# Two graph layers over 8192 nodes: twelve row sums of layer 0 transposed by VectorE and DMA, with changes to the first and last microseconds

## The diff under test

For rows 3 to 14 of layer 0, VectorE transposes each 32x32 square of the row's sum; four DMAs write the squares to memory, 32 floats at a time, so that each lands where it belongs, and one DMA reads the result back. The later steps of these rows move by three to four jobs. At the start the gate's input comes by ScalarE's queue, the gate's arithmetic and a table load move behind row 0, two blocks of x load ahead of the first tile, and block 1 is projected before the first job's matmuls. In the last row the two halves share the variance, root and reciprocal steps.

```diff
-WARM = 4, 2, 2
+BLOCKS_FIRST = 2
+WARM = 4, 4
...
+MOVED_ROWS = range(3, BLOCKS - 1)
+SQUARE = 32
+SQUARES = P // SQUARE
+ACT_STEPS["moved"] = {3: "partial", 8: "scale", 11: "std", 14: "x1 hi"}
+DVE_STEPS["moved"] = {2: "turn squares", 7: "inverse", 8: "y", 9: "stats a", 10: "stats b", 11: "rstd", 12: "norm a",
+                      13: "norm b", 14: "x1 lo"}
+SQUARES_OUT = 2 + RING + 1
+SQUARES_BACK = SQUARES_OUT + 2
+def kind(r):
+    return "moved" if r in MOVED_ROWS else ROWS[r][0]
+def turned_before(r):
+    return sum(1 for q in range(r) if q not in MOVED_ROWS)
+def moved_before(r):
+    return sum(1 for q in range(r) if q in MOVED_ROWS)
...
+        squares = nc.dram_tensor("squares", (len(MOVED_ROWS), BLOCK, FEAT), F32).ap()
+        moved_v = partial_in[:, :].rearrange("p (s f) -> p s f", s=SUBS)
... SyncE: the start, and in the loop over p behind the load of tile p
-            sp.dma_start(x_cols[:, 0, :], xT[:, 0:BLOCK]).then_inc(x_in[0], 16)
+            for t in range(BLOCKS_FIRST):
+                sp.dma_start(x_cols[:, t, :], xT[:, t * BLOCK:(t + 1) * BLOCK]).then_inc(x_in[t], 16)
...
+                for r in MOVED_ROWS:
+                    n = moved_before(r)
+                    if p == ROW_END[r] + SQUARES_OUT:
+                        sp.wait_ge(squares_made, n + 1)
+                        for i in range(SQUARES):
+                            feats = slice(i * SQUARE, (i + 1) * SQUARE)
+                            sp.dma_start(squares[n, :, feats].rearrange("(j a) f -> a j f", a=SQUARE),
+                                         sumT[feats, :].rearrange("a (j f) -> a j f", f=SQUARE)).then_inc(squares_out, 16)
+                    if p == ROW_END[r] + SQUARES_BACK:
+                        sp.wait_ge(squares_out, 16 * SQUARES * (n + 1))
+                        sp.wait_ge(part_made, r)
+                        sp.dma_start(moved_v, squares[n, :, :].rearrange("(s p) f -> p s f", p=P)).then_inc(squares_back, 16)
... ScalarE
+            act.dma_start(w_sb[:, :], w_nodes).then_inc(w_in, 16)
             act.wait_ge(w_in, 16)
             nc.scalar.activation(gate[:, :], w_sb[:, :], ACT.Sigmoid).then_inc(gate_made, 1)
-            nc.scalar.preload_act_table(ACT.Sqrt)
...
+                    if p == ROW_END[0]:
+                        nc.scalar.preload_act_table(ACT.Sqrt)
... VectorE
+                if step == "turn squares":
+                    dve.wait_ge(tile_used, ROW_END[r])
+                    dve.wait_ge(turned_made, turned_before(r))
+                    if moved_before(r):
+                        dve.wait_ge(squares_out, 16 * SQUARES * moved_before(r))
+                    nc.vector.transpose(sumT[:, :], acc[r % 2][:, :]).then_inc(squares_made, 1)
+                elif step == "inverse":
+                    if r in MOVED_ROWS:
+                        dve.wait_ge(squares_back, 16 * moved_before(r + 1))
...
             input_lo(0)
+            input_lo(1)
+            project_lo(0)
             dve.wait_ge(first_hi_made, 1)
             first_split(0).then_inc(first_lo_made, 1)
-            project_lo(0)
...
+                    if p == ROW_END[0]:
+                        gates()
... TensorE
             project(0)
-            warm(WARM[2])
+            project(1)
```

More of the change, by code:

```diff
@@ L96 @@
 }
-PE_STEPS = {0: {1: "turn"}, 1: {2: "turn"}}
+PE_STEPS = {0: {1: "turn"}, 1: {2: "turn"}, "moved": {}}
+MOVED_ROWS = range(3, BLOCKS - 1)
[12 more added lines that the diff above has]
+    return sum(1 for q in range(r) if q in MOVED_ROWS)
 TAIL = 13
@@ L108, in steps_due @@
 def steps_due(steps, p):
-    return [(r, steps[ROWS[r][0]][p + 1 - ROW_END[r]]) for r in range(LAST_ROW)
-            if p + 1 - ROW_END[r] in steps[ROWS[r][0]]]
+    return [(r, steps[kind(r)][p + 1 - ROW_END[r]]) for r in range(LAST_ROW) if p + 1 - ROW_END[r] in steps[kind(r)]]
 def graph_two_layers(nc, adj_tiles, xT, neigh_W, lin_WT, w_nodes, W_agg, partials, out):
@@ L211, in graph_two_layers @@
         half_stats = sem("half_stats")
[L212 to L215, removed]
         half_normed = sem("half_normed")
@@ L243, in graph_two_layers @@
         turned_made = sem("turned_made")
+        squares_made = sem("squares_made")
+        squares_out = sem("squares_out")
+        squares_back = sem("squares_back")
         part_made = sem("part_made")
@@ L284, in _ @@
                     sp.dma_start(raw(slot), adj_tiles[b * TILES + tile, :, :]).then_inc(tile_in[slot], 16)
-                for t in (1, 2) if p == 0 else (p + 2,):
-                    if t < TILES:
-                        sp.dma_start(x_cols[:, t, :], xT[:, t * BLOCK:(t + 1) * BLOCK]).then_inc(x_in[t], 16)
+                if p + 2 < TILES:
+                    t = p + 2
+                    sp.dma_start(x_cols[:, t, :], xT[:, t * BLOCK:(t + 1) * BLOCK]).then_inc(x_in[t], 16)
+                for r in MOVED_ROWS:
[10 more added lines that the diff above has]
+                        sp.dma_start(moved_v, squares[n, :, :].rearrange("(s p) f -> p s f", p=P)).then_inc(squares_back, 16)
                 if p == RING:
@@ L290, in _ @@
             last = LAYER1_ROWS[-1]
-            sp.wait_ge(half_normed, 1)
-            sp.dma_start(out[:, last * SUBS:last * SUBS + END_SUBS, :], stage[:, 0:END_SUBS, :]).then_inc(last_out_done, 16)
             sp.wait_ge(end_normed, 1)
@@ L299, in _ @@
         def _(pool):
-            pool.dma_start(w_sb[:, :], w_nodes).then_inc(w_in, 16)
             nc.gpsimd.memset(ident[:, :], 0.0).then_inc(ident_zero, 1)
@@ L316, in _ @@
                     pool.wait_ge(sum_added, i)
+                    if i == 1:
+                        pool.wait_ge(part_made, BLOCKS - 1)
                     pool.dma_start(partial_in[:, :], partials[b - FIRST_SHARING, :, :]).then_inc(partial_loaded, 16)
@@ L357, in finish @@
                     if r:
-                        act.wait_ge(turned_made, r)
+                        act.wait_ge(turned_made, turned_before(r))
+                    if moved_before(r):
+                        act.wait_ge(squares_out, 16 * SQUARES * moved_before(r))
                     nc.scalar.copy(sumT[:, :], acc[r % 2][:, :]).then_inc(sum_copied, 1)
@@ L369, in finish @@
                     for s in range(SUBS):
-                        done = nc.scalar.activation(part[:, s, 0:LAST], turned_v[:, s, 0:LAST], ACT.Copy,
+                        done = nc.scalar.activation(part[:, s, 0:LAST], (moved_v if r in MOVED_ROWS else turned_v)[:, s, 0:LAST], ACT.Copy,
                                                     scale=inv_deg[:, s:s + 1])
@@ L373, in finish @@
                 elif step in ("relu a", "relu b"):
-                    act.wait_ge(turned_made, r + 1)
+                    act.wait_ge(turned_made, turned_before(r + 1))
                     act.wait_ge(y_made, r)
@@ L408, in _ @@
             input_hi(0)
+            input_hi(1)
+            project_hi(0)
             first_cast(0).then_inc(first_hi_made, 1)
-            project_hi(0)
             first_cast(1).then_inc(hi_made, 1)
             residual(0)
-            input_hi(1)
             input_hi(2)
@@ L442, in _ @@
                 done.then_inc(half_relu, 1)
[L443 to L446, removed]
+            act.wait_ge(vare_made, BLOCKS)
+            nc.scalar.activation(std[:, :], vare[:, :], ACT.Sqrt).then_inc(std_made, 1)
             act.wait_ge(out_done, 16 * (BLOCKS - 1))
-            act.wait_ge(half_shift, 1)
+            act.wait_ge(shift_made, BLOCKS)
             for s in range(END_SUBS):
@@ L452, in _ @@
             done.then_inc(half_normed, 1)
+            act.wait_ge(half_normed, 1)
+            act.dma_start(out[:, last * SUBS:last * SUBS + END_SUBS, :], stage[:, 0:END_SUBS, :]).then_inc(last_out_done, 16)
         @block.vector
@@ L463, in _, with gates @@
                                     ALU.subtract).then_inc(first_w_lo_made, 1)
[L464 to L471, removed]
+            def gates():
+                dve.wait_ge(gate_made, 1)
+                nc.vector.tensor_scalar(keep[:, :], gate[:, :], -1.0, 2.0, ALU.mult, ALU.add).then_inc(kept_made, 1)
+                dve.wait_ge(kept_made, 1)
+                nc.vector.reciprocal(keep[:, :], keep[:, :]).then_inc(inv_kept_made, 1)
+                dve.wait_ge(inv_kept_made, 1)
+                nc.vector.tensor_tensor(gate[:, :], gate[:, :], keep[:, :], ALU.mult).then_inc(gate_scaled, 1)
+                nc.vector.scalar_tensor_tensor(out=eps_kept[:, :], in0=keep[:, :], scalar=EPS, in1=keep[:, :],
+                                               op0=ALU.mult, op1=ALU.mult)
             def input_lo(t):
@@ L487, in finish @@
                 nodes = slice(b * SUBS, (b + 1) * SUBS)
-                if step == "inverse":
-                    dve.wait_ge(turned_made, r + 1)
+                if step == "turn squares":
+                    dve.wait_ge(tile_used, ROW_END[r])
+                    dve.wait_ge(turned_made, turned_before(r))
+                    if moved_before(r):
```

(47 more changed lines are left out.)

## What the kernel has to compute

```python
# x (8192, 128), adj (8192, 8192), all float32
h = x @ neigh_W.T
deg = adj.sum(axis=1, keepdims=True) + 1.0
z = concatenate([x, adj @ h / deg], axis=-1) @ lin_W.T
x = layernorm(x + z)                               # layer 0
agg = relu(adj @ x @ W_agg)
s = sigmoid(w)[:, None]
x = layernorm(x + s * agg + (1.0 - s) * x)         # layer 1
```

## The kernel as it stood

| what | before |
|---|---|
| time, median (lowest, highest) | 1464.7 us (1464.32, 1465.52) |
| profiled execution: time, span | 1464.04 us, 1461.7 us |
| TensorE matmul busy | 1446.5 us (99%) |
| VectorE busy | 1044.6 us (71%) |
| ScalarE busy | 890.9 us (61%) |
| mean granted TensorE clock | 0.999 of full |
| DMA | 444.39 MB, mean 304 GB/s, 65483 packets |
| DMA share of 16 engines, 80 to 260 us | 0.91 |
| DMA share, 500 to 1030 us | 0.66 |

### Profiler output for the unedited kernel

How to read it: one execution, slowest core, us unless ns; L and a number is a source line. 1 busy time by engine, 2 the same in 40 slices (tenths; PEclk the granted TensorE clock), 3 DMA queues, 4 the chain that set the end, 5 groups by cost and what they waited for, 6 DMA issues and landing times.

```text
span 1461.7 us, 16452 instructions
## 1 busy us (share of the span) xinstructions
PE 1446.5 (99%) x6550; PEld 1202.7 (82%) x6550; DVE 1044.6 (71%) x758; ACT 890.9 (61%) x731; POOL 25.9 (2%) x56
## 2 busy tenths in 40 slices
PE   7999999999999999999999999999999999999998
PEld 6888888888888888888888888888888888888886
DVE  5888786686574655646464646445898989998998
ACT  6877676565464554535353535344778778777876
POOL 0000000000000000000000000000000000000000
PEclk9999999999999999999999999999999999999999
DMA  8889997797686866767575757567999999999990
GB/s 304 303 341 356 350 371 302 282 358 265 263 315 216 304 230 257 264 225 262 207 282 195 285 201 276 192 238 304 422 420 407 389 405 387 382 411 387 387 383 30
DMA packets 65483, 444.39 MB, mean 304 GB/s; under 512 B 7600, under 2 KB 8240, under 8 KB 13440
## 3 DMA queue, kind: packets, MB, share of 16 engines
q1 hardware_dynamic: 61632, 431.45, 77.2%
q0 software_dynamic: 3632, 11.83, 2.2%
q10 hardware_dynamic: 144, 0.07, 0.0%
HBM read 435.19 MB, written 8.13 MB: 303 GB/s over the span
## 4 chain that ended last, share of the span: by engine, by line
PE 98%; DVE 1%; ACT 1%; DMA 0%; issue 0%; ACTq 0%; DVEq 0%; POOLq 0%
PE acc L737 25%; PE acc L718 25%; PE acc L719 25%; PE h_ps L718 7%; PE h_ps L737 7%; PE h_ps L719 7%; PE h_ps L644 2%; PE turned L661 1%; DVE adj_lo L570 1%; PE turned L656 0%; DMA w_sb<-w_nodes 0%; ACT adj_hi L425 0%; PE acc L675 0%; ACT L329 0%; PE acc L678 0%
## 5 line engine op out<-in xcount | busy, mean ns | idle before, releaser
L570 DVE TENSOR_TENSOR adj_lo<-ring,adj_hi 128x2048 fp32r<-128x2048 f32 x303 | 693.8, 2290 | 365.2 <-ACT adj_hi L425 364.1
L425 ACT CAST adj_hi<-ring 128x2048 fp32r<-128x2048 f32 x303 | 580.2, 1915 | 473.8 <-PE h_ps L719 285.5
L718 PE MATMUL acc<-adj_hi,h 128*128 128x512 f32 x1020 | 398.7, 391 | 0.2 <-ACT adj_hi L425 0.2
L719 PE MATMUL acc<-adj_hi,h 128*128 128x512 f32 x1020 | 397.2, 389 | 0.0
L737 PE MATMUL acc<-adj_lo,h 128*128 128x512 f32 x1020 | 273.0, 389 | 0.3 <-DVE adj_lo L570 0.3
L570 DVE TENSOR_TENSOR adj_lo<-late_ring,adj_hi 128x2048 fp32r<-128x2048 f32 x103 | 235.8, 2289 | 33.3 <-ACT adj_hi L425 32.3
L425 ACT CAST adj_hi<-late_ring 128x2048 fp32r<-128x2048 f32 x103 | 197.2, 1915 | 64.4 <-PE acc L719 51.9
L718 PE MATMUL acc<-adj_hi,x_hi 128*128 128x512 f32 x604 | 236.4, 391 | 0.0
L719 PE MATMUL acc<-adj_hi,x_lo 128*128 128x512 f32 x604 | 235.1, 389 | 0.0
L737 PEld LDWEIGHTS acc<-adj_lo,h 128*128 128x128 f32 x1020 | 191.3, 188 | 40.9 <-DVE adj_lo L570 1.2
L718 PEld LDWEIGHTS acc<-adj_hi,h 128*128 128x128 f32 x1020 | 191.6, 188 | 39.6 <-issue 0.6
(11 more groups left out here) (92 smaller groups left out, 454.9 us busy)
## 6 DMA issues: line engine op xcount, KB each, us to landing
ring<-adj_tiles SPq DMA_DIRECT2D x303, 1024.0 KB, 5.6
late_ring<-adj_tiles SPq DMA_DIRECT2D x103, 1024.0 KB, 7.5
x_cols<-xT SPq DMA_DIRECT2D x16, 256.0 KB, 6.6
partials<-stage POOLq DMA_DIRECT2D x15, 256.0 KB, 3.9
partial_in<-partials POOLq DMA_DIRECT2D x15, 256.0 KB, 6.8
out<-stage POOLq DMA_DIRECT2D x15, 256.0 KB, 6.0
ring<-adj_tiles SPq DMA_DIRECT2D x2, 512.0 KB, 6.8
out<-stage SPq DMA_DIRECT2D x2, 128.0 KB, 1.8
```

The source lines that it names most:

```text
L425: nc.scalar.copy(adj_hi[:, p % HI_BUFS, :], raw(slot)).then_inc(hi_made, 1)
L570: nc.vector.tensor_tensor(adj_lo[:, p % LO_BUFS, :], raw(PLACES[p][0]), adj_hi[:, p % HI_BUFS, :].bitcast(F32), ALU.subtract).then_inc(lo_ ...
L718: nc.tensor.matmul(bank_[:, :], feat_hi[:, chunk + k, :], hi, start=(first and k == 0), stop=False)
L719: done = nc.tensor.matmul(bank_[:, :], feat_lo[:, chunk + k, :], hi, start=False, stop=(p == LAST_JOB and k == TILE_CHUNKS - 1))
```

## A guess before measuring

TensorE was taken to bound the kernel nearly everywhere, 99% busy. 1464.7 - 5.4 (turns) - 3.5 (start) + 16 (stall) gave 1472 us, 1512 with small pieces; 1496 was predicted, range 1464 to 1540.

## Timing with the edit

Run time went up by 3.1%.

| what | before | after |
|---|---|---|
| time, median of 5 (lowest, highest) | 1464.7 us (1463.89, 1466.21) | 1510.7 us (1509.06, 1511.69) |
| profiled span | 1461.7 us | 1508.5 us |
| TensorE matmul busy | 1446.5 us | 1456.6 us |
| mean granted TensorE clock | 0.999 | 0.985 |

The ratio is 1.0311, with a 95% interval of 1.0297 to 1.0325: slower by 46 us. TensorE has 48 instructions fewer and is busy 10 us longer.

What follows compares the result with a forecast made beforehand.

Steps and rivals of the forecast that it cites:

- Where the read back stands and when it is asked for: Moved rows: VectorE asks one job, 2.7 us, after the read back's issue; landing about 6.3 us, so VectorE stands 3.6 us.
- 0.84 us of slack: Time between a split's end at 243.80 and its use at 244.64, all that hides VectorE's standing from TensorE.
- The stall without the small pieces: TensorE loses about 2.7 us in each of rows 3 to 8, 16 us; after rows 9 to 13 shared jobs hide most.
- this part of the sum: Forecast without the small pieces' cost: 1464.7 - 5.4 - 3.5 + 16 is 1472 us.
- The small pieces: Write out of 2048 pieces of 128 bytes a row holds the queue some 5 us more: some 40 us in all.
- the likeliest case: Whole kernel: 1496 us, put between 1472 without and 1512 with the small pieces' cost; chance of slower 0.84.
- the sum with both terms in full: Whole kernel with the stall's 16 us and the small pieces' cost counted: 1512 us.
- The start: TensorE sits 5.2 us until x is split; a shorter ScalarE and VectorE chain gives back 3 to 4 us.
- The twelve turns: Twelve turns of four transposes leave TensorE at 0.45 us each, giving back 5.4 us.
- The strongest way to the other side: Cheap small pieces and a read back overtaking tile loads, landing within 3.5 us: nothing stands, 1456 us; chance of faster 0.12.

## Afterwards

### Why the prediction was right, and where its terms were off

**The cause.** The change is slower because VectorE, which runs its work in order, stands for the transposed sum on its way through memory ahead of splits (the low parts of the tiles) that TensorE needs. It waits 79.1 us in eleven of the twelve moved rows, 7.2 us each, and TensorE stands 42.1 us for it, against 0.3 us before. With nothing altered but VectorE and ScalarE asking two jobs later, the kernel took 1462.9 us in place of 1510.7, though the transfer back landed no sooner (6.6 us against 6.5). ScalarE's scale step needs VectorE's reciprocal and stands 73.8 us for it; both engines' steps were moved together, so what freeing VectorE alone would bring is not shown.

**Where the read back stands and when it is asked for (right).** The read back is the DMA that fetches the transposed sum. The prediction had VectorE ask for it one job, 2.7 us, behind its issue, a landing of 6.3 us and 0.84 us of slack. The median landing is 6.5 us. It named the six moved rows 3 to 8 as the dear ones, since single jobs (twelve matmuls) follow them: the stalls of TensorE there are 5.4, 6.5, 6.5, 6.1, 5.9 and 4.8 us, 35.2 us of the 42.1. Rows 9 to 13, with double jobs (twenty-four) soon behind them, lose 0.7 to 2.0 us each, and row 14 nothing. (The pace of 2.72 us for a tile load holds for a single job, but the timeline line that it was read from does not give it: its thirteen issues span twelve steps, 2.9 us each.)

**The stall without the small pieces, put at 16 us (too small).** This is the term that failed most. The prediction let the read back leave as soon as VectorE's sixth split behind the row's end frees a slot and the tile load has gone out, so that VectorE stands 3.6 us. It left out that the read back must first wait for the writes to land. With the writes in whole rows, so without small pieces, it landed even sooner than forecast, in 5.7 us, but it left 2.8 us after the sixth split on average. VectorE stood 5.7 us a row, TensorE 26.8 us in all in place of 16, and with 11.7 us of slower clock on top (matmul time 1454.9 us, 1443.2 in the kernel that asks later) the kernel took 1493.1 us where this part of the sum gave 1472. With the small pieces, as in the change, the departure came 3.4 us after the split, and the row adds up: 3.4 + 6.5 - 2.7 is the measured 7.2 us. But the wait for the writes cannot be saved by itself. With it taken away in eleven rows the read back left only 1.3 us sooner, since SyncE was still issuing a tile load behind the writes, its landing grew from 6.5 to 7.5 us, and the time stayed at 1508.7 us.

**The small pieces, put at 40 us (too large).** Whole rows in their place gave back 17.6 us. The hold itself was near the 5 us a row of the forecast: in row 3 SyncE needs 3.26 us for the four writes and 3.17 for the tile load behind them, with whole rows 1.82 and 0.35, so 4.3 us less. But most of it passes while the read back waits for the writes anyway; its departure and landing move by 0.6 and 0.8 us, and VectorE's wait by 1.5 us a row (79.1 against 62.3 us). The two errors in size offset each other, and the likeliest case lay 15 us under the measured time. That the sum with both terms in full, 1512 us, comes close to 1510.7 is luck: it has 56 us of stalls, where 42.1 us of standing and 13.4 us of slow clock were measured.

**TensorE's clock (missing).** The granted clock is 0.50 behind each of the stalls of rows 3 to 8 and behind that of row 12, for 3.1 to 5.6 us of matmul time, 30 us in all. Between the kernel after and the one that asks later, matmul time differs by 13.4 us at the same number of matmuls, against 37.0 us of idle time: a quarter of the loss has no place in the prediction.

**The start, put at 3.5 us (too small).** The second job's first matmul moved from 22.23 to 14.91 us, 7.3 us. With the start and the last row alone the kernel took 1459.3 us against 1465.3, so 6 us arrive at the end. The idle time before the first projection fell from 5.22 to 1.23 us as forecast. What was not: the projection's matmuls with the low part of x now take 0.28 us where 0.41 to 0.42 us were needed. That looks like the clock's higher level, as those of the kernel before take 0.28 us too from 18.30 on, but what brought it on sooner was not tested.

**The twelve turns, put at 5.4 us (not isolated).** In the trace of the kernel before each of the twelve delays TensorE by the forecast 0.45 us, but no run removes them without the way through memory. The kernel that asks later has them removed and is 3.6 us above the one that keeps them, so if they are worth 5.4 us the traffic takes back 9 us. There the casts wait 51.3 us for tile loads, against 24.7 us with no row moved.

**The strongest way to the other side** was cheap pieces and a read back that overtakes the tile loads and lands within 3.5 us. It does not: on the tile loads' own queue it takes 6.5 us, 5.7 us without small pieces, and on another queue 9.0.

### What to carry to other kernels

Work taken off a full engine is not free when it is waited for in the queue of an engine that feeds it. Compare the landing under load with the time until the ask, and ask late enough: two jobs, here 5.4 us, were worth 48 us. Count also what the transfer itself must wait for before it leaves: here the landing was forecast well, and the departure was 3.4 us late. Sending it sooner or on another queue need not bring it sooner: here the landing grew from 6.5 to 7.5 and to 9.0 us. And a stall can cost TensorE more than its length: here its clock was at half behind each of the six long stalls.

### What the runs showed of the hardware beyond what was expected

- The granted clock was 0.50 for 3.1 us of matmul time behind 5.4 us without matmuls, for 5.6 us behind 4.8 us, and for 3.3 us behind 2.0 us (row 12); the four-matmul group took 2.08 us in place of 1.07 us.
- A 256 KB read took 6.5 us to land on the tile loads' queue, where the issuing engine had stood until the writes ended, 7.5 us there without that wait, and 9.0 us on ScalarE's queue with the tile loads running on.
- Four DMAs of 64 KB in 128-byte pieces kept SyncE 3.26 us at issuing, in pieces of 2048 bytes 1.82 us; their landing was 5.8 us in both. The 1 MB tile load issued behind them kept it another 3.17 us, or 0.35 us.
- VectorE's transpose of 128x512 in 32x32 squares out of PSUM took 0.71 us; ScalarE's plain copy of the same sum took 0.57 us.
